# Third FFN matrix in tiles of its own, softmax in place in PSUM, four weight remainders moved to Pool, and a gate order that starts with group 0

## What was changed

Six things are changed together.

- Matrix 2 no longer takes over matrix 0's tiles. Its chunks get four tiles that lie over storage whose last readers are done by then, and they are loaded once the scores of group 1 are made (chunk 0), the V projection of group 1 is made (2 and 3) and the context of group 1 is made (1), not after `clip(0, c)`. Their `abs_sum` runs before, or right after, the first half of the second normalised input.
- The softmax of the attention works in place in the PSUM bank of the scores, and `scores_sb` is gone.
- The low parts of weight chunks 7, 8 and 9 move from VectorE to GpSimd, and that of chunk 6, on GpSimd already, moves forward in its order.
- The V projection of group 1 gets a PSUM bank of its own and comes right after `weigh_values(0)`; `scores(0)` is put inside `project(1, 3)`.
- The gates' order is: tiles 0 to 3 and 4 to 6 of group 0, tiles 0 to 3 of group 1, tiles 7, 8 and 9, 10 of both groups, tiles 4 to 6 of group 1.
- `down` takes its tiles in the order of the gates and waits for each gate alone, not for the last of its group.

```diff
+SCORES_AT = (1, 3, 2)
...
-GATES = ((0, 4, 0, 1), (4, 5, 0, 2), (5, 7, 0, 2), (7, 9, 0, 2), (9, 11, 0, 2), (0, 4, 1, 2))
+GATES = ((0, 4, 0, 1), (4, 7, 0, 1), (0, 4, 1, 2), (7, 9, 0, 2), (9, 11, 0, 2), (4, 7, 1, 2))
...
-    for n in range(NG):
-        entries += [("proj", n, NPROJ - 1)] + [("ctx", n, b) for b in range(GB)]
+    entries += [("proj", 0, NPROJ - 1)] + [("ctx", n, b) for n in range(NG) for b in range(GB)]
...
+        def late_raw(stack, chunks):
+            return [sb_in(stack)(f"ffn_late{c}", [P, (FFN_TILES[c + 1] - FFN_TILES[c]) * KD * P]) for c in chunks]
+        with ExitStack() as over:
+            late_last = late_raw(over, (2, 3))
...
-        sq, sm = sb("squares", [P, 512]), sb("scores_sb", [P, HEADS, SEQ])
+        sq = sb("squares", [P, 512])
...
+        with ExitStack() as over:
+            late_first = late_raw(over, (0, 1))
...
-        pr = sm
...
-        raw_ffn = [stage[0], stage[1], stage[0]]
...
+        def raw_ffn(w, c):
+            return stage[w][:, chunk(c)] if w < 2 else (late_first + late_last)[c][:, :]
...
             load_ffn(1, range(FFN_CHUNKS))
-            for c in range(FFN_CHUNKS):
-                sp.wait_ge(tern_done, clipped(0, c))
-                load_ffn(2, [c])
+            sp.wait_ge(dring_full, dring["scores", 1] + 1)
+            load_ffn(2, [0])
+            sp.wait_ge(v_full, 1)
+            load_ffn(2, [2, 3])
+            sp.wait_ge(both_full, bring["ctx", 1, GB - 1] + 1)
+            load_ffn(2, [1])
...
             add_rope(0, 4)
             inv_rms(2)
             add_rope(1, 2)
+            w_low(6)
             add_rope(1, 3)
+            add_rope(1, 4)
             inv_rms(3)
-            add_rope(1, 4)
             inv_rms(4)
-            w_low(6)
+            for j in range(7, NCHUNKS):
+                w_low(j)
             inv_std(2)
             inv_std(3)
...
             def take_v(n):
-                nc.scalar.copy(v[n][:, :], common("proj", n, NPROJ - 1)[:, :]).then_inc(act_read, 1)
+                if n == 0:
+                    nc.scalar.copy(v[0][:, :], common("proj", 0, NPROJ - 1)[:, :]).then_inc(act_read, 1)
+                else:
+                    act.wait_ge(v_full, 1)
+                    nc.scalar.copy(v[1][:, :], DVEB[DVE_BANK["scores", 1]][:, :]).then_inc(v_read, 1)
...
                 act.wait_ge(less_max, n + 1)
-                nc.scalar.activation(pr[:, :, :], sm[:, :, :], ACT.Exp).then_inc(exped, 1)
+                bank = DVEB[DVE_BANK["scores", n]]
+                nc.scalar.activation(bank[:, :], bank[:, :], ACT.Exp).then_inc(exped, 1)
             def context_high(n, b):
...
                 context_high(0, b)
+            take_v(1)
             take_turned(1, 4)
             w_high(9)
             abs_sum(0, 2)
             abs_sum(0, 3)
             exponentials(1)
-            take_v(1)
             for c in range(2):
                 abs_sum(1, c)
             for b in range(GB - len(DVE_CTX)):
                 context_high(1, b)
             for c in range(2, FFN_CHUNKS):
                 abs_sum(1, c)
+            for c in (0, 2, 3):
+                abs_sum(2, c)
             x2_high(0)
-            abs_sum(2, 0)
+            abs_sum(2, 1)
             tanh(0)
+            hidden_high(0)
             x2_high(1)
-            hidden_high(0)
-            abs_sum(2, 1)
-            tanh(1)
-            hidden_high(1)
-            abs_sum(2, 2)
-            abs_sum(2, 3)
-            for s in range(2, len(GATES)):
+            for s in range(1, len(GATES)):
                 tanh(s)
                 hidden_high(s)
...
             def take_scores(n):
-                bank = entry("scores", n)
-                if n > 0:
-                    dve.wait_ge(probs_turned, n)
-                nc.vector.transpose(sm[:, :, :].rearrange("p u k -> p (u k)"), bank[:, :]).then_inc(dring_read, 1)
-                dve.wait_ge(dring_read, dring["scores", n] + 1)
-                link(nc.vector.tensor_tensor(sm[:, :, :], sm[:, :, :], bcast(mask[:, :], [P, HEADS, SEQ], 1), ALU.add))
+                flat = entry("scores", n)[:, :]
+                sc = flat.rearrange("p (u k) -> p u k", k=SEQ)
+                link(nc.vector.transpose(flat, flat))
+                link(nc.vector.tensor_tensor(sc, sc, bcast(mask[:, :], [P, HEADS, SEQ], 1), ALU.add))
                 dve.wait_ge(rms_done, max(i for i, step in enumerate(MEAN_SQUARES) if step[0] == n) + 1)
-                link(nc.vector.tensor_tensor(sm[:, :, :], sm[:, :, :], bcast(rr[:, n, KV:], [P, HEADS, SEQ], 2), ALU.mult))
-                link(nc.vector.tensor_reduce(den_t[:, :, 0], sm[:, :, :], AX.X, ALU.max))
-                nc.vector.tensor_tensor(sm[:, :, :], sm[:, :, :], bcast(den_t[:, :, 0], [P, HEADS, SEQ], 2), ALU.subtract
-                                        ).then_inc(less_max, 1)
+                link(nc.vector.tensor_tensor(sc, sc, bcast(rr[:, n, KV:], [P, HEADS, SEQ], 2), ALU.mult))
+                link(nc.vector.tensor_reduce(den_t[:, :, 0], sc, AX.X, ALU.max))
+                nc.vector.tensor_tensor(sc, sc, bcast(den_t[:, :, 0], [P, HEADS, SEQ], 2), ALU.subtract).then_inc(less_max, 1)
             def finish_probs(n):
+                flat = DVEB[DVE_BANK["scores", n]][:, :]
+                pr = flat.rearrange("p (u k) -> p u k", k=SEQ)
                 dve.wait_ge(exped, n + 1)
-                link(nc.vector.tensor_reduce(den_t[:, :, 1], pr[:, :, :], AX.X, ALU.add))
+                link(nc.vector.tensor_reduce(den_t[:, :, 1], pr, AX.X, ALU.add))
                 link(nc.vector.reciprocal(rden[:, :], den_t[:, :, 1]))
-                link(nc.vector.tensor_tensor(pr[:, :, :], pr[:, :, :], bcast(rden[:, :], [P, HEADS, SEQ], 2), ALU.mult))
+                link(nc.vector.tensor_tensor(pr, pr, bcast(rden[:, :], [P, HEADS, SEQ], 2), ALU.mult))
                 if n > 0:
                     dve.wait_ge(both_full, bring["ctx", n - 1, GB - 1] + 1)
-                nc.vector.transpose(pT[:, :, :].rearrange("p u t -> p (u t)"), pr[:, :, :].rearrange("p u k -> p (u k)")
-                                    ).then_inc(probs_turned, 1)
+                nc.vector.transpose(pT[:, :, :].rearrange("p u t -> p (u t)"), flat).then_inc(dring_read, 1)
...
             take_scores(1)
-            w_low(7)
+            invert_gamma(0)
             finish_probs(1)
-            w_low(8)
             context_tops(1)
-            w_low(9)
             for b in range(GB):
                 context_low(1, b)
-            invert_gamma(0)
             take_out(0)
             clip(0, 0)
...
+            clip(1, 1)
             dve.wait_ge(dring_full, dring["x2", 0] + 1)
-            clip(1, 1)
             apply_norm(3, h2[1][:, :], x2n[:, :], x2n_done)
+            gate(0)
+            hidden_low(0)
             clip(0, 2)
             x2_low(1)
-            gate(0)
-            hidden_low(0)
             clip(1, 2)
+            gate(1)
+            hidden_low(1)
             clip(0, 3)
             clip(1, 3)
-            gate(1)
-            hidden_low(1)
+            gate(2)
+            hidden_low(2)
             invert_gamma(2)
             clip(2, 0)
-            gate(2)
-            hidden_low(2)
+            gate(3)
+            hidden_low(3)
             clip(2, 1)
             clip(2, 2)
-            gate(3)
-            hidden_low(3)
             clip(2, 3)
             for s in range(4, len(GATES)):
...
-                bank = enter_both("proj", n, c)
+                own = (n, c) == (1, NPROJ - 1)
+                if own:
+                    pe.wait_ge(h1_done, 1)
+                bank = DVEB[DVE_BANK["scores", 1]] if own else enter_both("proj", n, c)
                 for k in range(KD):
+                    if (n, c, k) == SCORES_AT:
+                        scores(0)
...
-                ins.then_inc(both_full, 1)
+                ins.then_inc(v_full if own else both_full, 1)
...
                 pe.wait_ge(ring_read, ring["turn", n, KV] + 1)
+                if n > 0:
+                    pe.wait_ge(v_read, 1)
...
-                pe.wait_ge(probs_turned, n + 1)
-                pe.wait_ge(act_read, read_by_act(bring["proj", n, NPROJ - 1]))
+                pe.wait_ge(dring_read, dring["scores", n] + 1)
+                if n == 0:
+                    pe.wait_ge(act_read, read_by_act(bring["proj", 0, NPROJ - 1]))
+                else:
+                    pe.wait_ge(v_read, 1)
...
-                        if s == 0 and m == 1 and t == f1 - 2:
+                        if s == 1 and m == 1 and t == f1 - 1:
                             turn_x2(1)
...
-                pe.wait_ge(hid_lo, max(s for s, step in enumerate(GATES) if step[2] <= n < step[3]) + 1)
-                for k in range(KF):
+                steps = [(s, k) for s, (f0, f1, n0, n1) in enumerate(GATES) if n0 <= n < n1 for k in range(f0, f1)]
+                for i, (s, k) in enumerate(steps):
+                    if k == GATES[s][0]:
+                        pe.wait_ge(hid_lo, s + 1)
...
```

(31 more changed lines are left out.)

## What the kernel has to compute

```python
def reference(x, Wq, Wk, Wv, Wo, qn_w, kn_w, w1, w2, w3):      # x: (64, 96, 512)
    # token attention over channels: q, k, v are 32 rows each, of length 512
    q, k, v = split(x, 3, axis=1)
    h = einsum('bts,bcs->bct', softmax(einsum('bct,bcs->bts', q * s, k * s)), v)   # (64, 32, 512)
    # attention over the 32 rows: 16 heads, 4 key/value heads, head size 128
    y = layernorm(h)
    q, k, v = heads(y @ Wq.T), heads(y @ Wk.T), heads(y @ Wv.T)
    q, k = rope(rms_norm(q, qn_w)), rope(rms_norm(k, kn_w))
    att = softmax(causal_mask(q @ k.T / sqrt(128)))
    h = h + (att @ v) @ Wo.T
    # FFN with ternary weights: quant(w) = clip(round(w / mean(|w|)), -1, 1), hidden size 1408
    y = layernorm(h)
    return h + (sigmoid(y @ quant(w1).T) * (y @ quant(w2).T)) @ quant(w3).T
```

## Where the time went without the edit

| what | before |
|---|---|
| time, median of 3 runs (lowest to highest) | 172.89 us (172.24 to 173.17) |
| the profiled execution: its time | 172.65 us |
| its span on the slowest core (all cores: 166.5 to 170.8) | 170.8 us |
| TensorE matmul busy | 144.2 us, 84% of the span |
| VectorE busy | 122.8 us, 72% |
| ScalarE busy | 93.6 us, 55% |
| GpSimd (POOL) busy | 81.0 us, 47% |
| chain of work that ended last, by engine | PE 50%, DVE 15%, issue 9%, ACT 8%, POOL 7%, DMA 7% |
| mean granted TensorE clock, slowest core (others) | 0.96 (0.979 to 0.987) |

### Profiler output for the unedited kernel

How to read it: one execution, slowest core, us unless ns; L and a number is a source line. 1 busy time by engine, 2 the same in 40 slices (tenths; PEclk the granted TensorE clock), 3 DMA queues, 4 the chain that set the end, 5 groups by cost and what they waited for, 6 DMA issues and landing times.

```text
span 170.8 us, 2484 instructions; the slowest of 8 cores (166.5 to 170.8 us)
## 1 busy us (share of the span) xinstructions
PE 144.2 (84%) x898; PEld 97.3 (57%) x898; DVE 122.8 (72%) x206; ACT 93.6 (55%) x200; POOL 81.0 (47%) x55
## 2 busy tenths in 40 slices
PE   0428989999899989999996799999988792999992
PEld 0205544433224866887784568878767672789440
DVE  1659698767689989743899629999899791886311
ACT  3346589956768368959888851870015336222100
POOL 8059999996862959996909950000403000000000
PEclk9999999999999999999999759999999998589999
DMA  5998999500242999494769991000075422000011
GB/s 183 231 204 192 204 362 323 163 4 2 65 180 54 324 254 290 120 274 140 240 221 309 255 325 35 0 0 4 0 244 159 109 65 104 0 0 4 0 61 61
DMA packets 5788, 24.62 MB, mean 144 GB/s; under 512 B 784, under 2 KB 912, under 8 KB 4112
## 3 DMA queue, kind: packets, MB, share of 16 engines
q1 hardware_dynamic: 5488, 23.94, 47.2%
q10 hardware_dynamic: 288, 0.52, 1.5%
HBM read 22.36 MB, written 0.52 MB: 134 GB/s over the span
## 4 chain that ended last, share of the span: by engine, by line
PE 50%; DVE 15%; issue 9%; ACT 8%; POOL 7%; DMA 7%; SPq 1%; POOLq 1%; DVEq 0%
DMA qk_thrice<-in_qk_thrice 5%; PE act_ring L942 4%; PE proj L1100 4%; PE proj L1101 4%; PE proj L991 4%; PE tok_out L1042 3%; PE proj L993 3%; PE proj L992 3%; POOL rstd L371 3%; ACT exps L451 3%; PE proj L926 3%; PE act_ring L1115 3%; PE act_ring L1114 3%; POOL w_lo L376 3%; PE tok_out L952 2%
## 5 line engine op out<-in xcount | busy, mean ns | idle before, releaser
L623 DVE TENSOR_REDUCE tok_den<-proj 128x1 f32<-128x512 f32 x32 | 20.5, 691 | 6.9 <-PE proj L926 6.9
L451 ACT ACTIVATE exps<-act_ring 128x512 f32<-128x512 f32 x32 | 18.5, 597 | 8.6 <-PE act_ring L942 7.9
L1100 PE MATMUL proj<-x_hi,ternary 128*128 128x128 f16 (+1 forms) x120 | 22.5, 261 | 0.5 <-DVE x_lo L764 0.5
L1101 PE MATMUL proj<-x_lo,ternary 128*128 128x128 f16 (+1 forms) x120 | 22.3, 260 | 0.0
L371 POOL TENSOR_TENSOR rstd<-var,minus_half 128x1 f32<-128x1 f32 x4 | 6.9, 1731 | 29.3 <-DVE var L645 29.3
L991 PE MATMUL proj<-w_hi,x_hi 128*128 128x512 f32 x48 | 19.7, 410 | 1.2 <-issue 0.7
L926 PE MATMUL proj<-qk_parts 96*128 96x512 f32 x32 | 12.7, 498 | 8.3 <-DVE qk_parts L796 6.1
L690 DVE TENSOR_TENSOR w_lo<-w_raw,w_hi 128x2048 fp32r<-128x2048 f32 x8 | 19.7, 2461 | 0.0
L993 PE MATMUL proj<-w_hi,x_lo 128*128 128x512 f32 x48 | 19.0, 395 | 0.0
L992 PE MATMUL proj<-w_lo,x_hi 128*128 128x512 f32 x48 | 18.9, 394 | 0.0
L486 ACT ACTIVATE ternary<-ffn_raw 128x1024 f16<-128x1024 f32 (+2 forms) x12 | 16.5, 1382 | 3.7 <-DMA ffn_raw<-in_w_ffn 3.7
(11 more groups left out here) (131 smaller groups left out, 306.5 us busy)
## 6 DMA issues: line engine op xcount, KB each, us to landing
w_raw<-in_w_attn SPq DMA_DIRECT2D x10, 1024.0 KB, 5.7
ffn_raw<-in_w_ffn SPq DMA_DIRECT2D x3, 1024.0 KB, 9.5
ffn_raw<-in_w_ffn SPq DMA_DIRECT2D x6, 512.0 KB, 12.7
ffn_raw<-in_w_ffn SPq DMA_DIRECT2D x3, 768.0 KB, 11.3
qk_thrice<-in_qk_thrice SPq DMA_DIRECT2D x4, 384.0 KB, 7.6
qk_raw<-in_qk SPq DMA_DIRECT2D x1, 512.0 KB, 5.5
qk_parts<-qk_high SPq DMA_DIRECT2D x2, 256.0 KB, 6.5
qk_parts<-qk_high ACTq DMA_DIRECT2D x2, 256.0 KB, 7.9
```

The source lines that it names most:

```text
L451: nc.scalar.activation(exp_tile(m, i)[:, :], bank[:, :], ACT.Exp, scale=TOK_SCALE).then_inc(ring_read, 1)
L623: ins = nc.vector.reduce_max(row_max[:, m, 2 * half + i:2 * half + i + 1], PB[2 * half + i][:, :], AX.X)
L1100: nc.tensor.matmul(dst, w, x2h[:, k, n0 * P:n1 * P], start=(k == 0), stop=False)
L1101: ins = nc.tensor.matmul(dst, w, x2l[:, k, n0 * P:n1 * P], start=False, stop=(k == KD - 1))
```

## Expected

TensorE, handed its work late in three places, was taken as the bound; 3.6 + 3.1 + 1 + 1.5 + 1 - 1.5 = 8.7 us off 172.9 gave 164.2 us, range 160.8 to 168.2 us.

## Timing with the edit

The kernel now needs 4.5% less time.

| | before | after |
|---|---|---|
| median (lowest to highest) | 172.56 us (170.56 to 173.17, 4 runs) | 164.33 us (163.84 to 164.38, and one of 176.61; 4 runs) |
| spans of the cores | 166.5 to 170.8 us | 159.9 to 162.6 us |
| granted TensorE clock, cores' means | 0.960 to 0.987 | 0.986 to 1.000 |

The ratio is 0.955, with a 95% interval from 0.944 to 0.966: 8.2 us came off the median.

What follows compares the result with a forecast made beforehand.

Steps and rivals of the forecast that it cites:

- The late load and the half clock behind it: FFN: loading matrix 2 early removes a 3.6 us stall and about 3.1 us lost at a clock of 0.55.
- Three tiles more of group 0 ahead of the second normalised input: Before the FFN's second input: three more group 0 tiles go ahead of a 1.46 us wait, counted as 1 us gained.
- gates waiting behind clips: FFN: VectorE becomes nearly as tight as TensorE, so gates wait behind clips; 1.5 us taken off the gain.
- the work that was forecast: VectorE after 118 us: some 33 us of work still left, clips above all.
- The V projection in the idle time before the output product: Start of output product: group 1's V projection fills 0.97 us of TensorE idle time, counted as 1 us.
- The clock term: Behind the output product's idle time: 1.5 of the 2.7 us lost at a clock of 0.75 return.
- GpSimd ready with the low parts near 113 us: Moved low parts: GpSimd, at 4.57 us for one, finishes the last near 113 us, before TensorE asks.
- The softmax in PSUM as nothing: Attention: working the softmax in PSUM was counted as no gain.

## Review

### Why the prediction was right, and where it was not

The forecast time, 164.2 us, met the measured 164.33. That it came so near is luck: three terms of the sum were wrong, and their errors cancelled. The main cause of the measured 8.2 us is a pair in the FFN stage (from the second residual addition to the last output's addition), not a single part. Matrix 2's early load took 3.7 us out of that stage (38.4 to 34.65 us when it was made alone). The new order of gates, with down products that wait for one gate each, took out 3.8 us more (34.67 to 30.8 us) once the load was early, and nothing while it was late (37.6 to 38.6 us, as before). The middle stage (from the first context copy of group 0 to that residual addition) gave the last 0.7 us on cores at full clock.

- **The late load and the half clock behind it: 6.7 us forecast, 3.7 measured.** This is the step that failed. The direction was right: with the load early, the stall is gone and the granted clock is 1.00 behind it. But 3.6 us of stall did not come back whole. While TensorE stood waiting for the load, VectorE caught up with its clips and gates and then idled 2.8 us itself; with the load early alone, TensorE waited 1.6 us for gates, for which it does not wait in the kernel before, and 0.7 us before the first down product, 2.3 us of new waits. And the half clock returned 2.6 us on core 7, where its 3.1 us had been read, and 1.5 us on core 2: the FFN stage of before took 37.5 us on some cores and 38.8 on others.
- **Three tiles more of group 0 ahead of the second normalised input: 1 us forecast, and gates waiting behind clips: 1.5 us lost.** Together -0.5 us, and measured 3.8 us gained. The order does not only cover the second input (1.9 us of waits, of which 0.9 stays); no gate is waited for any more, and the down products start before the last gates are done. The loss of 1.5 us never came, though VectorE had the work that was forecast: 31.9 us after 118 us, where some 33 were forecast.
- **The down products were in no term of the sum.** With their old wait for the last gate put back, TensorE stood 3.8 us before the first of them, and the kernel took 170.59 us beside 172.52 of the kernel before. This wait is all but absent from the trace of before (0.2 us there). The likely reason is that nothing else was early enough to run into it. Down products that wait for each gate under the old order of gates were not tried, so the two share the 3.8 us in a way that is not known.
- **The V projection in the idle time before the output product: 1 us, and 1.5 us of clock.** The middle stage gained 0.7 us on cores at full clock (31.16 to 30.48 us). Core 7 alone had run at a clock of 0.75 there, and it took 33.65 us before and 32.05 after, with its clock down both times. The clock term rested on that core, and on the wrong idle time: its clock had fallen before the 0.97 us that the V projection fills. A longer one, 1.71 to 1.81 us, stands before the context product on every core of the kernel before; the changed kernel still has it (1.81 to 1.85 us), as the V projection stands behind it, and there three cores drop their clock. Whether that idle time draws the clock down was not tried by itself. This term was 2.5 us, and 0.7 to 1.6 came.
- **GpSimd ready with the low parts near 113 us: right.** It ended at 113.1 us, and TensorE did not wait for it. The move was counted as nothing and carries 1.4 us: with the three low parts back on VectorE the middle stage took 31.85 us on the one core at full clock, with waits of 0.52 us for the probabilities and 1.00 us for a low part.
- **The softmax in PSUM as nothing:** its steps take 0.70 us each, as in SBUF (0.69), so nothing shows against it; it was not undone alone.

Added up by what was measured at full clock: 3.7 + 3.8 + 0.7 = 8.2 us. The difference of the medians is the same, but it compares slowest cores, on which the middle stage seems to weigh more: with both parts of the FFN stage changed and the middle stage of before, the kernel took 166.42 us beside 172.52, 6.1 us less, and on three of its cores the clock fell in the middle stage, which took 32.9 to 33.7 us there. Forecast against measured, the errors are 3.0 us too much for the load, 4.3 too little for the order with its gates and clips, and 1.8 too much for the V projection and its clock; 0.5 us is left of them, and 8.7 us of forecast gain became 8.2.

### What to carry to other kernels

Take the length of a stall on the chain as the most that its removal alone returns, and ask what other engines catch up on while it lasts, since that wait stands next in line; here 3.6 us of stall brought 2.3 us of new waits. Changes to one stage can be worth nothing apart and everything together, so an experiment that undoes one of them measures it in the company of the rest; do one alone as well before calling it useless or decisive. A clock or idle figure read on the slowest core needs a look at the other cores before it becomes a term, and a fall of the clock needs its time: what came after the fall did not cause it.

### What the runs showed of the hardware that was not expected

- **Whether an idle time costs the clock differs between cores that run the same program.** A wait of 3.8 us before the first down product was followed by a lower clock on seven cores and not on core 1; one of 1.84 us before the context product by a lower clock on three cores of the changed kernel and not on five (in the kernel before, 1.71 to 1.81 us, on one core of eight). The Trainium skill ("TensorE: Matmul & The Clock Gate", section "Why this matters for your kernels") advises against long idle gaps between bursts of matmuls, as TensorE drops to its lower clock after them. For the gap of 3.8 us the traces agree on seven cores, six of which took 1.7 us longer than core 1 and one 1.6, and on core 1 they do not.
- **A small VectorE operation ended with GpSimd's.** The scaling of 12 sums per partition took 1.03 us on core 0 of the changed kernel, where a low part ran on GpSimd, and 0.16 us on core 0 of the kernel before, where GpSimd had no work at that moment. From the timelines after:

```profile
86.60 4.63 POOL L392 TENSOR_TENSOR w_lo<-w_raw,w_hi 128x2048 fp32r<-128x2048 f32 x1
```

```profile
90.23 1.03 DVE L704 TENSOR_SCALAR mean_sq<-sums_sq 128x12 f32<-128x12 f32 x1
...
92.17 0.70 DVE L748 TENSOR_TENSOR tok_out<-tok_out,tok_rden 128x512 f32<-128x512 f32 x1
```

and before:

```profile
90.41 0.16 DVE L684 TENSOR_SCALAR mean_sq<-sums_sq 128x12 f32<-128x12 f32 x1
91.49 0.93 DVE L729 TENSOR_TENSOR scores_sb<-scores_sb,tok_rden 128x512 f32<-128x512 f32 x1
```

The long operation ends at 90.23 + 1.03 = 91.26 us, GpSimd's at 86.60 + 4.63 = 91.23 us. The Trainium skill ("SBUF — State Buffer", section "SBUF: two separate sides") says that VectorE, for some of its operations, and GpSimd share one pair of SBUF ports, which one of them holds for a whole instruction. The two ends agree with that. The softmax's scaling took 0.93 us in SBUF beside GpSimd and 0.70 us in PSUM; that the place makes this difference was not tried by itself.
